# A transformer layer on eight cores: order of the first loads, the place of the modulation's dot products, and dummy matmuls at the start

## The chip, the cores and the metric

One Trainium2 chip, all eight NeuronCores, one launch. Each core computes the layer for one of the eight sequences; nothing passes between cores. The time is that of the device, in microseconds, of the slowest core.

## What is computed

```python
def _layer_norm(x, g, b):
    mu = jnp.mean(x, axis=-1, keepdims=True)
    var = jnp.mean(jnp.square(x - mu), axis=-1, keepdims=True)
    return (x - mu) * jax.lax.rsqrt(var + EPS) * g + b
def _ada_norm(x, cond, g, b, w, bw):
    shift, scale = jnp.split(cond @ w + bw, 2, axis=-1)
    return _layer_norm(x, g, b) * (1.0 + scale[:, None, :]) + shift[:, None, :]
...
h = _ada_norm(x, cond, ln1_g, ln1_b, ada1_w, ada1_b)
q, k, v = (_split_heads(h @ w + b) for w, b in ((wq, bq), (wk, bk), (wv, bv)))
q, k = _apply_rotary(q, sin, cos), _apply_rotary(k, sin, cos)
attn = softmax(where(mask, q @ k.T / sqrt(16), -inf))
x = x + (attn @ v) @ wo + bo
h = _ada_norm(x, cond, ln2_g, ln2_b, ada2_w, ada2_b)
out = x + gelu(h @ ff_w1 + ff_b1, approximate=False) @ ff_w2 + ff_b2
```

(The lines behind the dots are put together from the reference.) Per core: x is 256 x 256 in float32, 16 heads of 16, cond 256 values, the hidden layer 1024 wide.

## The kernel before

Everything is written out by hand, engine by engine, with semaphores; each engine runs its list in order. Rows of the sequence stand on the partitions in two halves (t = 0, 1; TT), channels in two chunks of 128 (c; CC).

**Loads.** SP issues, in order: x's first half, ada of the first norm for scale (256 KB), the constants (identity, rotary table and all small vectors, 93 KB), ada for shift, rows (the q/k bias, 2 KB read for 64 partitions, 128 KB), the q/k weights in two halves, wv, bo, the second norm's ada, w1, w2, wo (L212 to L226). ACT issues x's second half and cond, one KB read for 128 partitions (L333, L334). POOL issues the mask.

**First norm.** DVE takes statistics per half (L424, L428), adds eps (L432), POOL raises to the power -0.5 (inverse_deviation, L242), DVE normalises (norm_rows, L436). TensorE transposes the four blocks (turn_norm, L638). The modulation is folded into one scale and one shift per channel, which lie on the partitions after the transpose. cond @ w is worked out on DVE as products with a running sum, one instruction per chunk (dots, L443, `CUSTOM_DVE_ANT_0`, with an accumulator read behind it). POOL prepares what does not depend on cond (gains, L249 to L255), then multiplies the scale's dots (scales, L261 to L266), and DVE adds the shift's dots (shifts, L449). ACT applies chunk 0 (L343) and DVE chunk 1 (L469) while they copy the transposed rows out of PSUM to hT.

**Q and K.** project_qk runs over four groups g of four heads: eight matmuls (L648; each float32) and one bias matmul (L654), which adds the bias row, split in a rounded high row and a low row, through a pick matrix. The high rows are cast on ACT (L339), the low ones subtracted on DVE (L476). DVE then multiplies by cosine and sine (products), DVE and POOL add (even, odd), and the results are stacked in parts (high_copies, q_low, keys_low, high).

**Then** the first pair of heads is transposed (turn_pair, L667, the first instruction of TensorE behind the four groups), V is projected, and a list by slots runs score maxima (L691), exponentials' scores (L721), products with V (L738), and so on. DVE takes maxima (L508), then dots for the second norm (L569, L573), casts of weights (weights_high, L539), normalises (L527, L529). Behind the output projection come nine dummy matmuls (keep_warm(WARM_NORM), L631), the second norm and the two products of the feed-forward part (L839, L846, L866).

Ten dummy matmuls (128 x 512, bfloat16, L631) run at the very start of TensorE's list, before the first transposes.

Of the kernel before, what the change touches and what calls it, by code (L numbers as in the profile page):

```python
# [58 lines left out]
WARM_START, WARM_NORM = 10, 9  # L59
# [3 lines left out]
def layer_kernel(nc, x_d, cond_d, mask_d, consts_d, ada_d, wqk_d, wv_d, wo_d, w1_d, w2_d, rows_d, bo_d, bff2_d,  # L63
                 out_d):
    ctx = ExitStack()
    with ctx:
# [71 lines left out]
        ps_qk = [bank[n][:, 0:TT * GC] for n in (7, 3, 2, 4)]  # L138
        ps_v = bank[7]
# [70 lines left out]
        def _(sp):  # L210
            xv = x_d.rearrange("(t p) c -> p t c", p=P)
            sp.dma_start(x_sb[:, 0, :], xv[:, 0, :]).then_inc(x_in[0], 16)  # L212
            sp.dma_start(ada[:, 0, 0], ada_d[:, 0, 0]).then_inc(ada_in[0][0], 16)
            sp.dma_start(consts[:], consts_d).then_inc(consts_in, 16)
            sp.dma_start(ada[:, 0, 1], ada_d[:, 0, 1]).then_inc(ada_in[0][1], 16)
            sp.dma_start(rows[:], rows_d.partition_broadcast(LO_ROW + 32)).then_inc(rows_in, 16)
            sp.dma_start(wqk[:, 0:NG // 2], wqk_d[:, 0:NG // 2]).then_inc(wqk_in[0], 16)
            sp.dma_start(wqk[:, NG // 2:NG], wqk_d[:, NG // 2:NG]).then_inc(wqk_in[1], 16)
            sp.dma_start(wv[:], wv_d).then_inc(wv_in, 16)
            sp.dma_start(bo_bc[:], bo_d.partition_broadcast(P)).then_inc(bo_in, 16)  # L220
            for k in range(2):
                sp.dma_start(ada[:, 1, k], ada_d[:, 1, k]).then_inc(ada_in[1][k], 16)
# [11 lines left out]
        def _(pool):  # L234
# [392 lines left out]
        def _(pe):  # L627
# [155 lines left out]
            for g in range(NG):  # L783
                project_qk(g)
# [141 lines left out]
```

## Time and profile before

| | us |
|---|---|
| median of three runs | 74.92 |
| the three runs | 70.31, 74.92, 121.69 |
| span of the profiled execution, slowest core | 67.7 |
| spans of the eight cores | 65.1 to 67.7 |

| engine | busy us | share of the span |
|---|---|---|
| TensorE matmul | 56.4 | 83% |
| VectorE | 43.0 | 63% |
| ScalarE | 28.6 | 42% |
| GpSimd | 28.3 | 42% |

The profile is of one execution, core 6, the slowest. The profiled execution has no time of its own beside its span, which is measured from the first to the last instruction of the core; a run's time has more around it. PE is TensorE, DVE VectorE, ACT ScalarE, POOL GpSimd, SP the engine that only issues transfers. The granted clock is given as a share of 2.4 GHz; 0.50 is 1.2 GHz. A row of the view by windows gives the stretch, its length, then busy time and number of instructions of PE, PEld (weight loads), DVE, ACT and POOL, and behind them the mean granted clock, the busy share of the DMA engines and GB/s.

### The profile page before, as it was taken

What the parts mean: (1) busy time and instruction counts of PE and PEld (TensorE: products, weight loads), DVE (VectorE), ACT (ScalarE), POOL (GpSimd) and SP (SyncE); (2) the same over time, 40 slices, a digit from 0 to 9 for tenths busy, and PEclk for the clock granted to TensorE, in tenths of its full rate; (3) what the DMA queues carried; (4) which work ended last, traced back from release to release, by engine and by line L of the source; (5) the groups of instructions that cost most, each with busy time, mean ns of one, the idle gap of its engine ahead of it and who ended that gap; (6) DMA issues with size and microseconds to landing.
All of it is one profiled execution on the core that took longest, in us unless ns stands there. A gap on an engine that the chain in (4) does not pass through costs nothing.

```text
span 67.7 us, 1131 instructions; the slowest of 8 cores (65.1 to 67.7 us)
## 1 busy us (share of the span) xinstructions
PE 56.4 (83%) x367; PEld 40.5 (60%) x367; DVE 43.0 (63%) x133; ACT 28.6 (42%) x58; POOL 28.3 (42%) x60
## 2 busy tenths in 40 slices
PE   3991014399999999999999999999899699999940
PEld 1320012489779866677766555567363499999930
DVE  4091414836364599778897896869667986991120
ACT  0800003300200247585998799784280909720000
POOL 3242019962062080199898254996009910000000
PEclk9999955555555999999999999999999999999999
DMA  0976996799999200000000000000000000000202
GB/s 0 233 70 149 280 275 211 294 421 372 354 240 73 30 5 0 10 5 0 0 0 0 0 0 0 10 5 0 0 0 0 0 0 0 10 0 0 78 0 78
DMA packets 2710, 5.41 MB, mean 80 GB/s; under 512 B 336, under 2 KB 1360, under 8 KB 2448
## 3 DMA queue, kind: packets, MB, share of 16 engines
q1 hardware_dynamic: 2384, 5.08, 28.1%
q10 hardware_dynamic: 288, 0.26, 1.1%
q8 instruction: 3, 0.05, 0.3%
q14 instruction: 3, 0.02, 0.1%
q0 software_dynamic: 32, 0.00, 0.0%
HBM read 5.08 MB, written 0.26 MB: 79 GB/s over the span
## 4 chain that ended last, share of the span: by engine, by line
PE 67%; DMA 12%; DVE 8%; POOL 2%; ACT 2%; issue 2%; SPq 1%; DVEq 0%; ACTq 0%
DMA consts<-consts_dram 12%; PE bank L648 12%; PE bank L667 11%; PE bank L866 8%; PE bank L691 8%; PE bank L839 6%; PE bank L721 4%; PE bank L738 3%; DVE w2s L539 3%; PE bank L631 3%; PE bank L661 3%; PE bank L846 3%; PE bank L654 3%; PE bank L775 2%; DVE row_max L508 2%
## 5 line engine op out<-in xcount | busy, mean ns | idle before, releaser
L508 DVE TENSOR_REDUCE row_max<-bank 128x2 f32<-128x512 f32 x16 | 10.8, 689 | 2.1 <-PE bank L691 1.7
L648 PE MATMUL bank<-wqk,hT 128*128 128x128 f32 x32 | 8.1, 435 | 1.9 <-ACT hT L343 1.9
L371 ACT ACTIVATE pT<-bank 128x512 f32<-128x512 f32 x16 | 8.9, 604 | 0.7 <-PE bank L721 0.7
L648 PEld LDWEIGHTS bank<-wqk,hT 128*128 128x128 f32 x32 | 7.1, 326 | 3.0 <-issue 3.0
L353 ACT ACTIVATE qkT<-bank 128x512 fp32r<-128x512 f32 x8 | 4.8, 600 | 8.0 <-PE bank L667 7.9
L667 PE MATMUL bank<-consts,stack 128*128 128x128 f32 x48 | 7.9, 287 | 0.1
L631 PE MATMUL bank<-warm 128*128 128x512 bf16 x19 | 6.3, 495 | 1.2 <-DVE warm L451 1.2
L691 PE MATMUL bank<-qkT 64*128 64x256 f32 x32 | 6.8, 322 | 0.1
L328 POOL TENSOR_TENSOR w1s<-w,w1s 128x512 fp32r<-128x512 f32 x4 | 5.2, 1306 | 3.3 <-DVE w1s L539 3.1
L667 PEld LDWEIGHTS bank<-consts,stack 128*128 128x128 f32 x48 | 5.0, 141 | 2.0 <-DVE stack L520 0.7
L691 PEld LDWEIGHTS bank<-qkT 64*128 64x128 f32 x32 | 4.2, 185 | 2.9 <-issue 2.5
L866 PE MATMUL bank<-w2s,gs 128*128 128x256 f32 x48 | 5.8, 281 | 0.0
L443 DVE CUSTOM_DVE_ANT_0 ada_prod<-ada,cond_bc 128x256 f32<-128x256 f32 x8 | 3.1, 422 | 4.2 <-DMA cond_bc<-cond_dram 2.3
L638 PE MATMUL bank<-consts,xn 128*128 128x128 f32 x8 | 2.0, 366 | 4.5 <-DMA consts<-consts_dram 4.4
L866 PEld LDWEIGHTS bank<-w2s,gs 128*128 128x128 f32 x48 | 5.7, 189 | 0.0
L721 PE MATMUL bank<-qmT,qkT 64*128 64x256 f32 x32 | 5.4, 309 | 0.0
L328 POOL TENSOR_TENSOR w2s<-w,w2s 128x512 fp32r<-128x512 f32 x4 | 5.2, 1317 | 0.0
L839 PE MATMUL bank<-h2s,w1s 128*128 128x256 f32 x32 | 4.7, 282 | 0.5 <-ACT h2s L410 0.5
L297 POOL TENSOR_TENSOR stack<-rot,stack 128x128 f32<-128x128 f32 x4 | 2.1, 513 | 7.3 <-DVE stack L496 7.3
L242 POOL TENSOR_TENSOR rstd<-var_eps,minus_half 128x1 f32<-128x1 f32 x4 | 2.2, 559 | 6.4 <-DVE var_eps L432 6.3
L483 DVE TENSOR_TENSOR rcos<-bank,consts 128x256 f32<-128x256 f32 x4 | 1.7, 424 | 5.0 <-PE bank L654 5.0
L738 PE MATMUL bank<-pT,v_ones 128*32 128x256 f32 x64 | 4.9, 388 | 0.0
(93 smaller groups left out, 98.0 us busy)
## 6 DMA issues: line engine op xcount, KB each, us to landing
w<-w_dram SPq DMA_DIRECT2D x2, 1024.0 KB, 13.0
ada<-ada_dram SPq DMA_DIRECT2D x4, 256.0 KB, 9.0
wqk<-wqk_dram SPq DMA_DIRECT2D x2, 256.0 KB, 8.4
wv<-wv_dram SPq DMA_DIRECT2D x1, 256.0 KB, 8.4
wo<-wo_dram SPq DMA_DIRECT2D x1, 256.0 KB, 14.5
out_dram<-x_sb SPq DMA_DIRECT2D x2, 128.0 KB, 1.7
x_sb<-x_dram ACTq DMA_DIRECT2D x1, 128.0 KB, 2.7
x_sb<-x_dram SPq DMA_DIRECT2D x1, 128.0 KB, 2.5
```

The lines of the kernel that those rows point to most:

```text
L328: pool.tensor_tensor(low, w, high.bitcast(F32), ALU.subtract).then_inc(w_lo, 1)
L353: act.activation(qkT[:, n].rearrange("p k s -> p (k s)"), ps_turn[n % 2][:], ACT.Copy).then_inc(pair_ready, 1)
L371: act.activation(pT[:, h % (3 * G4), :, :].rearrange("p t s -> p (t s)"), ps_exp[h][:], ACT.Exp, scale=SCALE).then_inc(exp_done, 1)
L508: dve.tensor_reduce(row_max[:, :, h:h + 1].rearrange("p t a -> p (t a)"), ps_max[h % 2][:].rearrange("p (t n) -> p t n", t=TT), AX_X, ALU. ...
L631: pe.matmul(to[:], warm[:, 0:P], warm[:], start=True, stop=True)
L648: pe.matmul(ps_qk[g][:, t * GC:(t + 1) * GC], hT[:, c, t * P:(t + 1) * P], wqk[:, g, c, :], start=(t == 0 and c == 0), stop=False, skip_gr ...
L667: op = pe.transpose(to[:, t * P:(t + 1) * P], stack[:, t, g, first:first + 2, :].rearrange("p n c -> p (n c)"), ident)
L691: op = pe.matmul(ps_max[h % 2][:, t * S:(t + 1) * S], qkT[r:r + BLK, n, 0, t * P:(t + 1) * P], qkT[r:r + BLK, n, 1, :], start=True, stop=True)
L721: op = pe.matmul(ps_exp[h][:, t * S:(t + 1) * S], qkT[r:r + BLK, n, 1, t * P:(t + 1) * P], qmT[r:r + BLK, n, :], start=True, stop=True)
L738: op = pe.matmul(ps_pv[g][i * VB:(i + 1) * VB, :], v_ones[:, t, h, :], pT[:, h % (3 * G4), t, :], start=(t == 0), stop=(t == TT - 1), skip ...
L839: pe.matmul(ps_f[f % len(ps_f)], w1s[:, lw, c, f * P:(f + 1) * P], h2s[:, 0, c, :], start=(c == 0 and lw == 0), stop=False)
L866: op = pe.matmul(ps_y[t], gs[:, f, la, t * P:(t + 1) * P], w2s[:, lw, f, :], start=(f == 0 and k == 0), stop=(f == FC - 1 and k == 2))
```

## The change

It does the following. SP's list begins with the first norm's ada, shift's part first, then both halves of x; w1 comes ahead of the second norm's ada. The constants go to ACT's list. cond is no longer read 128 times from memory: one row of 1 KB is loaded onto a zeroed tile and a matmul with a pick matrix spreads it over the partitions into PSUM (spread_cond), from where the first norm's dots read it; DVE copies it to SBUF for the second. The q/k bias likewise comes in two rows instead of 64. The dots of the first norm stand behind both norm_rows. The shift's dot starts its sum from the gain, and one instruction per chunk (affine) makes scale and shift; scales and its four POOL instructions are gone, for both norms. The bias rows' high and low part are made on POOL. project_qk runs chunk by chunk instead of half by half, and the bias matmul is a function of its own, called behind each group. Dummy matmuls stand at three more places: 3 behind spread_cond, 13 behind the transposes, 4 behind a wait for ada. Further zeroing of small tiles on DVE comes with it.

The diff's core:

```diff
-WARM_START, WARM_NORM = 10, 9
+WARM_START, WARM_X, WARM_H, WARM_AFF, WARM_NORM = 10, 3, 13, 4, 9
...
+        cond_row, pick_one = g32[:, 0, :], g32[:, 1, 0:P]
...
+        ps_cond = bank[0][:, 0:H]
...
             xv = x_d.rearrange("(t p) c -> p t c", p=P)
-            sp.dma_start(x_sb[:, 0, :], xv[:, 0, :]).then_inc(x_in[0], 16)
-            sp.dma_start(ada[:, 0, 0], ada_d[:, 0, 0]).then_inc(ada_in[0][0], 16)
-            sp.dma_start(consts[:], consts_d).then_inc(consts_in, 16)
-            sp.dma_start(ada[:, 0, 1], ada_d[:, 0, 1]).then_inc(ada_in[0][1], 16)
-            sp.dma_start(rows[:], rows_d.partition_broadcast(LO_ROW + 32)).then_inc(rows_in, 16)
-            sp.dma_start(wqk[:, 0:NG // 2], wqk_d[:, 0:NG // 2]).then_inc(wqk_in[0], 16)
-            sp.dma_start(wqk[:, NG // 2:NG], wqk_d[:, NG // 2:NG]).then_inc(wqk_in[1], 16)
+            for k in (1, 0):
+                sp.dma_start(ada[:, 0, k], ada_d[:, 0, k]).then_inc(ada_in[0][k], 16)
+            for t in range(TT):
+                sp.dma_start(x_sb[:, t, :], xv[:, t, :]).then_inc(x_in[t], 16)
+            for n in range(2):
+                sp.dma_start(wqk[:, n * NG // 2:(n + 1) * NG // 2],
+                             wqk_d[:, n * NG // 2:(n + 1) * NG // 2]).then_inc(wqk_in[n], 16)
             sp.dma_start(wv[:], wv_d).then_inc(wv_in, 16)
             sp.dma_start(bo_bc[:], bo_d.partition_broadcast(P)).then_inc(bo_in, 16)
+            sp.dma_start(w1[:], w1_d).then_inc(w1_in, 16)
             for k in range(2):
                 sp.dma_start(ada[:, 1, k], ada_d[:, 1, k]).then_inc(ada_in[1][k], 16)
-            sp.dma_start(w1[:], w1_d).then_inc(w1_in, 16)
             sp.dma_start(w2[:], w2_d).then_inc(w2_in, 16)
...
-                for k, name in ((0, "g"), (1, "b")):
-                    pool.tensor_tensor(gain[:, n, k, :], one_scale[:, n, :], vec(f"ln{n + 1}_{name}", 0, CC),
+                for to, name in ((base[:, n, 0, :], "g"), (gain[:, n, :], "b")):
+                    pool.tensor_tensor(to, one_scale[:, n, :], vec(f"ln{n + 1}_{name}", 0, CC),
                                        ALU.mult).then_inc(gain_done, 1)
                 pool.wait_ge(gain_done, 3 * n + 2)
-                pool.tensor_tensor(gain[:, n, 1, :], gain[:, n, 1, :], vec(f"ada{n + 1}_b", 0, CC),
+                pool.tensor_tensor(gain[:, n, :], gain[:, n, :], vec(f"ada{n + 1}_b", 0, CC),
                                    ALU.add).then_inc(gain_done, 1)
-
-            def scales(n):
-                pool.wait_ge(dot_done[0], CC * (n + 1))
-                for k, name in ((0, "g"), (1, "b")):
-                    pool.tensor_tensor(scaled[:, n, k, :], ada_dot[:, n, 0, :], vec(f"ln{n + 1}_{name}", 0, CC),
-                                       ALU.mult).then_inc(scaled_done, 1)
-                pool.wait_ge(scaled_done, 2 * (n + 1))
-                pool.wait_ge(gain_done, 3 * (n + 1))
-                pool.tensor_tensor(aff[:, n, 0, :], scaled[:, n, 0, :], gain[:, n, 0, :], ALU.add).then_inc(scale_ready, 1)
-                pool.tensor_tensor(aff_part[:, n, :], scaled[:, n, 1, :], gain[:, n, 1, :], ALU.add).then_inc(scale_ready, 1)
 
             inverse_deviation(0)
             gains(0)
-            scales(0)
...
+            pool.wait_ge(rows_in, 32)
+            pool.tensor_copy(row_parts[:], rows[:]).then_inc(rows_hi, 1)
+            pool.wait_ge(rows_hi, 1)
+            pool.tensor_tensor(row_parts[LO_ROW:, :], rows[LO_ROW:, :], row_parts[LO_ROW:, :].bitcast(F32),
+                               ALU.subtract).then_inc(rows_lo, 1)
+            pool.wait_ge(rows_lo, 1)
...
-                if n == W_PIECES:
-                    scales(1)
...
-            act.dma_start(x_sb[:, 1, :], x_d[P:2 * P, :]).then_inc(x_in[1], 16)
-            act.dma_start(cond_bc[:], cond_d.partition_broadcast(P)).then_inc(cond_in, 16)
+            act.dma_start(consts[:], consts_d).then_inc(consts_in, 16)
+            act.wait_ge(cond_zero, 1)
+            act.dma_start(cond_row[0:1, :], cond_d.unsqueeze(0)).then_inc(cond_in, 16)
+            act.wait_ge(rows_zero, 1)
+            for row in (0, LO_ROW):
+                act.dma_start(rows[row:row + 1, :], rows_d).then_inc(rows_in, 16)
 
             act.wait_ge(spare_set, 1)
             act.activation(spare[:, 1:2], spare[:, 0:1], ACT.Exp)
-            act.wait_ge(rows_in, 16)
-            act.activation(row_parts[:], rows[:], ACT.Copy).then_inc(rows_hi, 1)
-
-            act.wait_ge(aff_ready, 1)
+
+            act.wait_ge(aff_ready[0], 1)
...
-            def dots(n, k):
-                dve.wait_ge(cond_in, 16)
-                dve.wait_ge(ada_in[n][k], 16)
+            def dot(n, k, c, start, to, done):
+                dve.tensor_tensor_reduce(ada_prod[:, k, c, :], ada[:, n, k, c, :], ps_cond if n == 0 else cond_bc[:], 1.0, start,
+                                         ALU.mult, ALU.add, to).then_inc(done, 1)
+
+            def shifts(n):
+
+                dve.wait_ge(cond_spread, 1)
+                dve.wait_ge(gain_done, 3 * (n + 1))
+                dve.wait_ge(ada_in[n][1], 16)
                 for c in range(CC):
-                    dve.tensor_tensor_reduce(ada_prod[:, k, c, :], ada[:, n, k, c, :], cond_bc[:], 1.0, 0.0, ALU.mult, ALU.add,
-                                             ada_dot[:, n, k, c:c + 1]).then_inc(dot_done[k], 1)
-
-            def shifts(n):
-                dve.wait_ge(dot_done[1], CC * (n + 1))
-                dve.wait_ge(scale_ready, 2 * (n + 1))
-                dve.tensor_tensor(aff[:, n, 1, :], aff_part[:, n, :], ada_dot[:, n, 1, :], ALU.add).then_inc(aff_ready, 1)
+                    dot(n, 1, c, gain[:, n, c:c + 1], base[:, n, 1, c:c + 1], shift_dot)
+
+            def affine(n, c):
+
+                dve.wait_ge(ada_in[n][0], 16)
+                dot(n, 0, c, 0.0, ada_dot[:, n, c:c + 1], scale_dot)
+                dve.wait_ge(scale_dot, CC * n + c + 1)
+                dve.wait_ge(shift_dot, CC * n + c + 1)
+                at = VECS[f"ln{n + 1}_g"][0]
+                dve.scalar_tensor_tensor(aff[:, n, :, c], consts[:, at:at + 2 * CC].rearrange("p (k c) -> p k c", k=2)[:, :, c],
+                                         ada_dot[:, n, c:c + 1], base[:, n, :, c], ALU.mult, ALU.add).then_inc(aff_ready[c], 1)
 
             dve.memset(warm[:], 0.0).then_inc(warm_set, 1)
             dve.memset(spare[:, 0:1], 0.0).then_inc(spare_set, 1)
+            dve.memset(cond_row, 0.0).then_inc(cond_zero, 1)
+            dve.memset(rows[:], 0.0).then_inc(rows_zero, 1)
+            dve.memset(pick_one, 0.0).then_inc(pick_zero, 1)
             dve.memset(pick[:].bitcast(F32), 0.0).then_inc(pick_zero, 1)
-            dve.wait_ge(pick_zero, 1)
+            dve.wait_ge(pick_zero, 2)
+            dve.memset(pick_one[0:1, :], 1.0).then_inc(one_set, 1)
...
-            norm_rows(0, 0)
-            dots(0, 0)
-            norm_rows(0, 1)
-            dots(0, 1)
+            for t in range(TT):
+                norm_rows(0, t)
+            dve.wait_ge(cond_spread, 1)
+            dve.tensor_copy(cond_bc[:], ps_cond).then_inc(cond_copied, 1)
             shifts(0)
+            for c in range(CC):
+                affine(0, c)
             dve.wait_ge(xT_done, CC)
-            dve.wait_ge(aff_ready, 1)
+            dve.wait_ge(aff_ready[1], 1)
...
-            dve.wait_ge(rows_hi, 1)
-            dve.tensor_tensor(row_parts[LO_ROW:, :], rows[LO_ROW:, :], row_parts[LO_ROW:, :].bitcast(F32),
-                              ALU.subtract).then_inc(rows_lo, 1)
...
-            dots(1, 0)
+            dve.wait_ge(cond_copied, 1)
+            shifts(1)
             weights_high(3)
             weights_high(4)
             normalise(0)
-            dots(1, 1)
+            affine(1, 0)
             weights_high(5)
             normalise(1)
             weights_high(6)
@@ -579,7 +592,7 @@
             copy_a(0)
             normalise(3)
             copy_a(1)
-            shifts(1)
+            affine(1, 1)
...
-            def project_qk(g):
-                pe.wait_ge(wqk_in[2 * g // NG], 16)
-                for t in range(TT):
-                    for c in range(CC):
-                        if g == 0 and t == 0:
-                            pe.wait_ge(h_ready[c], 1)
-                        pe.matmul(ps_qk[g][:, t * GC:(t + 1) * GC], hT[:, c, t * P:(t + 1) * P], wqk[:, g, c, :],
-                                  start=(t == 0 and c == 0), stop=False, skip_group_check=True)
-
+            def spread_cond():
+                pe.wait_ge(one_set, 1)
+                pe.wait_ge(cond_in, 16)
+                pe.matmul(ps_cond, pick_one, cond_row, start=True, stop=True).then_inc(cond_spread, 1)
+
+            def qk_bias(g):
                 if g == 0:
                     pe.wait_ge(pick_set, 2)
                     pe.wait_ge(rows_lo, 1)
                 pe.matmul(ps_qk[g], pick[:], row_parts[:, g * GC:(g + 1) * GC].unsqueeze(1).to_broadcast([LO_ROW + 32, TT, GC]),
                           start=False, stop=True, skip_group_check=True).then_inc(qk_done, 1)
+
+            def project_qk(g):
+                pe.wait_ge(wqk_in[2 * g // NG], 16)
+                for c in range(CC):
+                    for t in range(TT):
+                        if g == 0 and t == 0:
+                            pe.wait_ge(h_ready[c], 1)
+                        pe.matmul(ps_qk[g][:, t * GC:(t + 1) * GC], hT[:, c, t * P:(t + 1) * P], wqk[:, g, c, :],
+                                  start=(c == 0 and t == 0), stop=False, skip_group_check=True)
...
-            keep_warm(WARM_START, bank[4])
+            keep_warm(WARM_START, bank[1])
+            spread_cond()
+            keep_warm(WARM_X, bank[1])
             pe.wait_ge(consts_in, 16)
             turn_norm(0)
+            keep_warm(WARM_H, bank[1])
+            for n in range(2):
+                pe.wait_ge(ada_in[0][n], 16)
+            keep_warm(WARM_AFF, bank[1])
             for g in range(NG):
                 project_qk(g)
+                qk_bias(g)
```

## Rows read from the trace of the kernel before

**Rows 1.** Spans and mean granted clock of two of the eight cores.

```profile
core 1: 65.2 us, clock 0.995
...
core 6: 67.7 us, clock 0.899
```

**Rows 2.** Chain of waits, core 6: start us, us, what.

```profile
1.64 8.14 DMA consts<-consts_dram
...
11.98 0.17 DVE aff L449
...
12.88 2.05 PE bank L648 x8
...
50.12 1.94 PE bank L631 x9
```

**Rows 3.** Timeline, core 6, TensorE: start us, us, line, operation, [idle before <-releaser].

```profile
9.82 1.11 PE L638 MATMUL bank<-consts,xn 128*128 128x128 f32 x4 [4.44 <-DMA consts<-consts_dram]
...
22.57 0.66 PE L667 MATMUL bank<-consts,stack 128*128 128x128 f32 x4
```

**Rows 4.** Timeline, core 1, TensorE, same columns.

```profile
12.70 2.05 PE L648 MATMUL bank<-wqk,hT 128*128 128x128 f32 x8 [2.06 <-ACT hT L343]
...
18.71 1.16 PE L648 MATMUL bank<-wqk,hT 128*128 128x128 f32 x8
...
20.11 0.66 PE L667 MATMUL bank<-consts,stack 128*128 128x128 f32 x4
```

**Rows 5.** Windows (columns as described under the profile): core 6, then core 7.

```profile
1.00:7.00 6.00, 4.20 (x10) 1.31 (x10) 2.44 (x12) 1.49 (x2) 2.01 (x4) 1.00 0.71 137
7.00:9.00 2.00, 0.00 (x0) 0.00 (x0) 1.11 (x5) 0.00 (x0) 0.00 (x0) 0.85 1.00 279
13.00:15.00 2.00, 2.00 (x9) 1.78 (x9) 1.13 (x3) 0.00 (x0) 1.54 (x5) 0.50 0.99 402
...
1.00:7.00 6.00, 4.45 (x10) 1.35 (x10) 2.44 (x12) 1.49 (x2) 2.01 (x4) 1.00 0.82 119
7.00:9.00 2.00, 0.90 (x3) 0.51 (x4) 1.10 (x5) 0.00 (x0) 0.77 (x3) 1.00 0.96 174
```

**Rows 6.** DMA issues of core 6: KB each, median us from issue to landing.

```profile
x_sb<-x_dram SPq DMA_DIRECT2D x1, 128.0 KB, 2.5
...
cond_bc<-cond_dram ACTq DMA_DIRECT2D x1, 128.0 KB, 6.5
...
consts<-consts_dram SPq DMA_DIRECT2D x1, 93.0 KB, 8.1
...
mask_u<-mask_dram POOLq DMA_DIRECT2D x1, 0.2 KB, 7.9
```

**Rows 7.** Timeline, core 6, DVE and POOL at the first norm.

```profile
3.28 0.43 DVE L424 BATCH_NORM_STATS2 stats<-x_sb 128x6 f32<-128x256 f32 x1 [1.53 <-DMA x_sb<-x_dram]
...
4.87 0.41 DVE L436 TENSOR_SCALAR xn<-x_sb,mv,rstd 128x256 f32<-128x256 f32 x1
...
9.86 0.22 POOL L249 TENSOR_SCALAR one_scale<-consts 128x2 f32<-128x2 f32 x1 [4.37 <-DMA consts<-consts_dram]
...
10.58 0.20 POOL L255 TENSOR_TENSOR gain<-gain,consts 128x2 f32<-128x2 f32 x1
...
10.62 0.43 DVE L443 CUSTOM_DVE_ANT_0 ada_prod<-ada,cond_bc 128x256 f32<-128x256 f32 x1 [1.89 <-DMA ada<-ada_dram]
```

**Rows 8.** Timeline, core 6: POOL's memsets, then DVE at the second norm.

```profile
11.81 0.84 POOL L272 MEMSET stack<- 128x832 f32 x1
...
12.92 0.50 POOL L277 MEMSET v_ones<- 128x480 f32 x1
...
49.73 0.43 DVE L424 BATCH_NORM_STATS2 stats<-bank 128x6 f32<-128x256 f32 x1 [0.63 <-PE bank L775]
```

**Rows 9.** Groups of instructions, core 6: line, operation, shapes, xcount | busy us, mean ns | idle.

```profile
L328 POOL TENSOR_TENSOR w1s<-w,w1s 128x512 fp32r<-128x512 f32 x4 | 5.2, 1306 | 3.3 <-DVE w1s L539 3.1
...
L324 POOL CAST w1s<-w 128x512 fp32r<-128x512 f32 x2 | 1.2, 610 | 0.0
```

More of the change, by code:

```diff
@@ L78, in layer_kernel @@
         ada_prod = sb("ada_prod", [P, 2, CC, H])
-        ada_dot = sb("ada_dot", [P, 2, 2, CC])
+        ada_dot = sb("ada_dot", [P, 2, CC])
         one_scale = sb("one_scale", [P, 2, CC])
-        gain = sb("gain", [P, 2, 2, CC])
-        scaled = sb("scaled", [P, 2, 2, CC])
-        aff_part = sb("aff_part", [P, 2, CC])
+        gain = sb("gain", [P, 2, CC])
+        base = sb("base", [P, 2, 2, CC])
         aff = sb("aff", [P, 2, 2, CC])
@@ L158, in layer_kernel @@
         rows_in, bo_in, bff2_in, mask_in = sem("rows_in"), sem("bo_in"), sem("bff2_in"), sem("mask_in")
+        one_set = sem("one_set")
         warm_set, spare_set, pads_set = sem("warm_set"), sem("spare_set"), sem("pads_set")
-        rows_hi, rows_lo, pick_zero, pick_set = sem("rows_hi"), sem("rows_lo"), sem("pick_zero"), sem("pick_set")
+        cond_zero, rows_zero, rows_hi, rows_lo, pick_zero, pick_set = (
+            sem("cond_zero"), sem("rows_zero"), sem("rows_hi"), sem("rows_lo"), sem("pick_zero"), sem("pick_set"))
+        cond_spread = sem("cond_spread")
         mask_ready, mask_set = sem("mask_ready"), sem("mask_set")
@@ L164, in layer_kernel @@
             sem("xT_done"), [sem("h0_ready"), sem("h1_ready")])
-        one_added, gain_done, dot_done, scaled_done, scale_ready, aff_ready = (
-            sem("one_added"), sem("gain_done"), [sem("scale_dot"), sem("shift_dot")], sem("scaled_done"), sem("scale_ready"),
-            sem("aff_ready"))
+        one_added, gain_done, scale_dot, shift_dot, cond_copied, aff_ready = (
+            sem("one_added"), sem("gain_done"), sem("scale_dot"), sem("shift_dot"), sem("cond_copied"),
+            [sem("aff0_ready"), sem("aff1_ready")])
         qk_done, cos_done, sin_done, even_rotated, odd_rotated = (
@@ L404, in _ @@
             act.activation(spare[:, 1:2], spare[:, 0:1], ACT.Gelu)
-            act.wait_ge(aff_ready, 2)
+            act.wait_ge(aff_ready[0], 2)
             for to, done in ((h2s[:, 0, 0], h2_hi[0]), (h2[:, 0], h2_ready[0])):
@@ L592, in _ @@
                 norm_rows(1, t)
+            dve.wait_ge(aff_ready[1], 2)
             for to, done in ((h2s[:, 0, 1], h2_hi[1]), (h2[:, 1], h2_ready[1])):
```

## The prediction

> **What bounds the kernel now.** I read the cores first. The slowest, core 6, spans 67.7 us, core 1 65.2; the mean granted clocks differ too, 0.899 against 0.995 [rows 1]. Then the chain of waits of core 6: a transfer (constants) until 9.8 us, small work of POOL, DVE and ACT until 12.9, and from there TensorE with hardly a gap to the end [rows 2]. The first q/k group, eight matmuls L648, takes 2.05 us on core 6 [rows 2]. Core 1's first takes 2.05 as well, but its fourth 1.16 [rows 4]. Granted clock 0.50 (the 1.2 GHz level) stands over core 6's stretch 13 to 15 with TensorE busy throughout [rows 5]. So the four groups run mostly at 1.2 GHz on the slow cores, and cores differ in when 2.4 GHz returns. (Core 1 has no row with 0.50 there; the duration decides.)
>
> The transposes of the first head pair (the first L667 row) start at 22.57 on core 6 and 20.11 on core 1 [rows 3, 4]. From there to the end it is 45.1 us on both (67.7 - 22.57, 65.2 - 20.11). Everything behind this point is TensorE's own pace, and cores differ only ahead of it. That gives the frame: span = time of the first L667 + 45.1. Core 1 ran its fourth group at full clock directly ahead of it and has no longer tail, so DVE keeps up with full-clock groups too.
>
> No time of the profiled execution by itself is given. The fastest run, 70.31, lies 2.6 over the span 67.7. I take span + 2.6 as its time and predict against 70.3; the median shown, 74.92, is 6.6% above that and holds a disturbance that I do not model.
>
> **x behind the modulation weights.** Now x lands first (2.5 us after issue), cond after 6.5, constants after 8.1 [rows 6]. With the change 512 KB of ada stand before x on SP's queue and 93 KB of constants run beside them from ACT's: with x's 256 KB and the small rows 866 KB must land. Lower end: 128 KB landed 2.5 us after the issue at 0.73 [rows 6], the other 738 KB at the 402 GB/s of 13 to 15 us [rows 5] take 1.8: x is complete at 5.1. Upper end: the rates as they are. Core 6 moved 137 GB/s x 6 us = 822 KB until 7.0, and the rest at 279 GB/s makes 7.2. Core 7 moved 714 KB, and 152 KB more at 174 GB/s make 7.9 [rows 5]. The slowest core counts and the bytes are nearly those of before; but two broadcasts (cond, 128 KB, and rows, 128 KB) are gone from that stretch and two small loads take their place. I take 7.4, near the upper end.
>
> The Trainium skill (DMA: Bandwidth & Descriptors, section Issuing engines are not separate DMA queues) says that transfers issued by different engines share the same 16 DMA engines and that a second issuer saves issue time only. That speaks against any gain from the constants on ACT's queue; by it the bytes add up as above, and the row on cond, 6.5 us on ACT's queue for 128 KB, agrees.
>
> **cond.** TensorE's list now waits for it ahead of the transposes. It is 1 KB, issued by ACT behind the constants, about 1.6 us in. The nearest rows are x, 2.5 us from issue to landing, and the mask, 0.2 KB and 7.9 us [rows 6]: 4.1 or 9.5. At 9.5 its matmul (about 0.4), three dummies (0.65) and four transposes instead of two come ahead of the other dummies: +1.3. At 4.1 the first ten dummies hide it. The mask went in 128 pieces from POOL, cond goes in one, so I take hidden.
>
> **From x to hT.** x's second half at 7.4: statistics to normalised rows takes 2.0 us by core 6's first half (3.28 to the end of the first L436, 4.87 + 0.41) [rows 7], so 9.4. If both halves land together it is 2.7, 0.7 more. POOL: 0.8 of DVE's small work and 0.6 of inverse deviation until 8.8 (both lie inside those 2.0), then the gains 0.92 (9.86 to 10.78) [rows 7], 9.8. DVE: copy of cond_bc 0.35, then at 9.8 two shift dots (0.43 each [rows 7], overlapping by some 0.08), 10.5; the scale dot 0.43, the affine instruction 0.17 and hops make 0.7: 11.2; from the end of L449 by ACT's hT to TensorE it takes 0.73 today (12.15 to 12.88) [rows 2]: 11.9. The second chunk's affine is done at 11.9 too, and DVE's hT, about as long as ACT's, ends near 12.5. The old chain behind the last dot (scales on POOL, shift on DVE) is removed, but the dots now stand behind the normalised rows; what the shorter chain saves stays under the next item.
>
> **Dummy matmuls.** A full-clock one costs 0.216 (nine in 1.94, [rows 2]), one at 1.2 GHz about 0.43 (ten in 4.45 with the last one's tail, [rows 5], core 7). Behind the transposes (9.4, 0.1 to start, 0.3 for two, half of the four in 0.66 of [rows 3]: 9.8) stand 13 + 4 = 17: 3.7 us, until 13.45. hT is ready at 12.5, so at full clock about 0.9 us of dummies lie on the path. At 1.2 GHz all 17 take 7.3. The first burst shows the clock rising inside ten dummies on core 6 (4.20) and not inside them on core 7 (4.45) [rows 5]: 0.25 saved is 1.2 of them fast, so it rose some 3.7 us after their start. With the transposes counted from 9.5, such a rise leaves eight of the 17 slow: +1.7. None fast is +3.6, no slow one 0. Started cold I take 1.8. The gap that makes them cold: today TensorE idles 4.4 us until 9.82 on core 6 [rows 3], and the mean clock of 7 to 9 us is 0.85 and later 0.50 [rows 5]. With the change cond's matmul and three dummies fill a part, and x's first transposes come about 8.9, so the gap is some 2 us, and the 17 dummies follow. I take warm.
>
> **The four groups.** At full clock 1.16, and 1.40 with its bias matmul (18.71 to 20.11, [rows 4]): 5.6 instead of core 6's 9.7 (12.88 to 22.57). That is -4.1. Each bias matmul stays behind its group. It waits for the low rows, now on POOL: gains end 9.8, memsets 1.6 (11.81 to 13.42) [rows 8], a cast of 0.61, a subtraction of 1.31, both by POOL's rows of the same width [rows 9]: 13.3, and the first bias matmul is due at 13.45 + 1.1, so the cover is 1.2 us. Without it each us late counts in full.
>
> **Second norm.** The last dot and its affine instruction (0.7 for the 0.16 of L449) now stand right ahead of the second statistics, where DVE idled 0.63 [rows 8]: 0 to +0.1. One dot (0.35) leaves DVE's busy stretch ahead of the heads' normalisation: 0 to -0.2. POOL loses four small operations, none of them in the chain of waits there: 0. The second norm's ada, now behind w1, is used only behind the last maximum, which w1 has to be there for as well: hidden. If it were not, each us late would hold DVE ahead of the heads' normalisation.
>
> **Sum.** Start of the groups 12.88 -> 13.45, +0.6; groups -4.1; rest 0: 67.7 - 3.5 = 64.2, first L667 at 19.1. Plus 2.6: 66.7 us, 5% under 70.3. Bounds of the sum: x between 5.1 and 7.9 gives -2.3 and +0.5, the norm chain up to +0.7, cond up to +1.3, a cold start +1.8 (to 2.9), the second norm -0.2 to +0.1.
>
> **Rivals.**
> 1. Forecast (0.50): groups at full clock, x near 7.4; 65.3 to 67.6.
> 2. Fast loads (0.20): the slow start (137 GB/s until 7 us against 402 later, [rows 5]) comes from the broadcasts and vanishes; x at 5.1 to 6.0 gives 64.4 to 65.3. For it: cond and rows read one short piece again and again in just this stretch. Against: ada's own packets share it. The Trainium skill (DMA: Bandwidth & Descriptors, Anatomy of one DMA) gives 2.0 us and bytes over 436 GB/s: x at 4.7 and a time of 64.0, an estimate; the constants, landed 8.1 us after issue, disagree with such a law here.
> 3. Cold dummies (0.12): the gap takes the clock away and the 17 dummies, on the path, win it back: 66.7 + 1.8 = 68.5.
> 4. No change (0.12): x at about 9 to 10.5 and a cold start; the groups start at 16.9 to 18.4 and so give back the 4.1: 70.1 to 71.7.
> 5. Slower (0.06): x lands like the load that stood behind 512 KB and the broadcasts, core 6's second ada, which DVE got at 10.6 [rows 7] (a core with slower loads later still). Starting cold, every us counts: from x at 10.6 on the time is over 71.7, at 11.5 72.6.
>
> **Numbers.** A measurement of this kernel tells about 2% from no change. Rivals 1 to 3 lie more than 2% under 70.3 (68.9): faster 0.82; within 0.12; slower 0.06. The range goes from rival 2's end to the lower part of rival 4: 64.2 to 70.5.
>
> **What would show it.** x's landing and the first statistics at 6.5 to 8 us; the first q/k group 1.16 and not 2.05; groups starting at once behind the last dummy, not behind ACT; the pitch 1.40; first L667 at about 19; 45.1 behind it. Wrong would be: x after 9, cond after it, dummies at 0.43 behind the transposes, a bias matmul waiting for POOL, or the tail growing.

## The result, and the profile after

The changed kernel is slower: 73.17 us median (72.31 to 73.97, 22 runs) against 71.8 for the kernel before (22 runs, the three shown above among them). The ratio of the two is 1.040, with an interval of 1.031 to 1.048; it leaves out executions that were disturbed (one die at a lower clock, or well above the fastest of the same kernel); with all of them in, the medians are 1.9% apart. The profiled execution took 73.03. Forecast were 66.7, in a range that ended at 70.5.

The cores (span, mean granted clock), the same view as [rows 1]:

```profile
core 1: 71.3 us, clock 0.910
...
core 5: 66.8 us, clock 0.974
```

Timeline of core 1, the slowest, TensorE (columns as in [rows 3]):

```profile
1.18 4.33 PE L645 MATMUL bank<-warm 128*128 128x512 bf16 x10 [1.18 <-DVE warm L461]
8.22 0.75 PE L659 MATMUL bank<-g 128*128 128x256 f32 x2 [2.71 <-DMA g<-cond_dram]
8.76 1.49 PE L645 MATMUL bank<-warm 128*128 128x512 bf16 x3
13.43 1.25 PE L652 MATMUL bank<-consts,xn 128*128 128x128 f32 x4 [3.18 <-DVE xn L436]
14.47 6.04 PE L645 MATMUL bank<-warm 128*128 128x512 bf16 x17
20.34 1.05 PE L674 MATMUL bank<-wqk,hT 128*128 128x128 f32 x8
21.33 0.38 PE L665 MATMUL bank<-row_parts,pick 64*128 64x256 f32 x1
21.64 1.16 PE L674 MATMUL bank<-wqk,hT 128*128 128x128 f32 x8
...
25.84 0.66 PE L687 MATMUL bank<-consts,stack 128*128 128x128 f32 x4
```

Its DVE, where [rows 7] had x's statistics at 3.28:

```profile
11.28 0.43 DVE L424 BATCH_NORM_STATS2 stats<-x_sb 128x6 f32<-128x256 f32 x1 [8.43 <-DMA x_sb<-x_dram]
...
12.03 0.41 DVE L424 BATCH_NORM_STATS2 stats<-x_sb 128x6 f32<-128x256 f32 x1
...
13.52 0.41 DVE L436 TENSOR_SCALAR xn<-x_sb,mv,rstd 128x256 f32<-128x256 f32 x1 [0.24 <-POOL rstd L246]
...
14.54 0.48 DVE L440 CUSTOM_DVE_ANT_0 ada_prod<-ada,bank,gain 128x256 f32<-128x256 f32 x1 [0.28 <-issue]
...
16.74 0.55 DVE L485 TENSOR_SCALAR hT<-bank,aff 128x256 f32<-128x256 f32 x1
```

Windows of core 1 (columns as in [rows 5]), and DMA issues of the page (as in [rows 6]):

```profile
1.00:7.00 6.00, 4.33 (x10) 1.34 (x10) 1.64 (x9) 1.49 (x2) 0.89 (x2) 1.00 0.77 100
7.00:9.00 2.00, 0.78 (x3) 0.55 (x4) 0.00 (x0) 0.00 (x0) 0.00 (x0) 0.92 0.71 183
9.00:11.00 2.00, 1.25 (x3) 0.15 (x1) 0.00 (x0) 0.00 (x0) 0.00 (x0) 0.50 0.84 216
...
64.00:66.80 2.80, 2.80 (x24) 2.80 (x23) 0.51 (x2) 0.00 (x0) 0.00 (x0) 0.84 0.00 0
```

```profile
ada<-ada_dram SPq DMA_DIRECT2D x4, 256.0 KB, 8.4
...
x_sb<-x_dram SPq DMA_DIRECT2D x2, 128.0 KB, 9.6
```

The four groups run at full clock, as the change intends: 1.05 and 1.16 us, 5.5 from 20.34 to 25.84, where core 6 of before needed 9.7. But they start at 20.3 instead of 12.9. DVE waits 8.43 us for x, which lands 9.6 us after its issue (2.5 before, [rows 6]). All that time TensorE does little, loses its clock (0.50 from 9 us on), and runs the 17 dummies of after in 5.9 us (14.47 to 20.34) although hT is ready at 17.3. The tail, 71.3 - 25.84 = 45.5, is nearly as before. Over the eight cores x's first statistics start at 7.8 to 11.3, the groups at 16.5 to 20.4.

My sum against this, on the slowest core (span 64.2 forecast, 71.3 found):

| term | forecast | found | us more |
|---|---|---|---|
| x complete (statistics start) | 7.4 | 11.28 | 3.9 |
| from there to the start of the dummies | 2.4 | 3.19 | 0.8 |
| 17 dummies until the first group | 3.65 | 5.87 | 2.2 |
| four groups with bias | 5.6 | 5.5 | -0.1 |
| tail | 45.1 | 45.5 | 0.4 |

The last digit is rounded; the sum is 7.1. Around the span this execution has 73.03 - 71.3 = 1.7 us, not my 2.6, so the time is off by 6.3. In every execution on record that has both numbers, of either kernel, the time lies 1.7 to 1.9 us above the longest span; the profiled execution of before, with 67.7, therefore took about 69.5 (an estimate), and I had joined its span to the time of another run.

### The profile page after: what moved, and what is told of

The parts are those of the page before. It is cut to its first block, busy times and chain, and to the rows that moved or that the text cites. A ratio compares the mean times of both kernels' runs of the same rounds, so it can differ in the third digit from the quotient of the medians.

```text
span 71.3 us, 1178 instructions; the slowest of 8 cores (66.8 to 71.3 us)
## 1 busy us (share of the span) xinstructions
PE 60.7 (85%) x389; PEld 40.4 (57%) x389; DVE 44.9 (63%) x139; ACT 28.0 (39%) x57; POOL 27.5 (39%) x54
## 4 chain that ended last, share of the span: by engine, by line
PE 66%; DMA 14%; DVE 13%; issue 2%; ACT 1%; SPq 1%; ACTq 0%
DMA x_sb<-x_dram 14%; PE bank L645 11%; PE bank L687 10%; PE bank L893 9%; PE bank L711 7%; PE bank L674 6%; PE bank L866 6%; PE bank L681 3%; PE bank L873 3%; DVE w2s L551 3%; PE bank L741 2%; PE bank L758 2%; PE bank L652 2%; PE bank L795 2%; DVE row_max L520 2%; PE bank L665 2%
## 5 line engine op out<-in xcount | busy, mean ns | idle before, releaser
L645 PE MATMUL bank<-warm 128*128 128x512 bf16 x39 | 14.0, 528 | 1.2 <-DVE warm L461 1.2
L645 PEld LDWEIGHTS bank<-warm 128*128 128x128 bf16 x39 | 4.9, 128 | 8.3 <-issue 5.5
L687 PE MATMUL bank<-consts,stack 128*128 128x128 f32 x48 | 7.9, 287 | 0.1
L246 POOL TENSOR_TENSOR rstd<-var_eps,minus_half 128x1 f32<-128x1 f32 x4 | 2.2, 558 | 14.7 <-DVE var_eps L432 14.6
L893 PE MATMUL bank<-w2s,gs 128*128 128x256 f32 x48 | 6.3, 296 | 0.0
L893 PEld LDWEIGHTS bank<-w2s,gs 128*128 128x128 f32 x48 | 6.2, 208 | 0.0
L687 PEld LDWEIGHTS bank<-consts,stack 128*128 128x128 f32 x48 | 5.0, 140 | 2.0 <-DVE stack L532 0.7
L424 DVE BATCH_NORM_STATS2 stats<-x_sb 128x6 f32<-128x256 f32 x2 | 0.8, 422 | 8.4 <-DMA x_sb<-x_dram 8.4
L343 ACT ACTIVATE hT<-bank,aff 128x256 f32<-128x256 f32 x1 | 0.6, 564 | 11.9 <-DVE aff L458 11.9
L674 PE MATMUL bank<-wqk,hT 128*128 128x128 f32 x32 | 4.5, 284 | 0.0
## 6 DMA issues: line engine op xcount, KB each, us to landing
w<-w_dram SPq DMA_DIRECT2D x2, 1024.0 KB, 10.5
wqk<-wqk_dram SPq DMA_DIRECT2D x2, 256.0 KB, 10.2
```

What stands on the lines that cost most here:

```text
L645: pe.matmul(to[:], warm[:, 0:P], warm[:], start=True, stop=True)
L674: pe.matmul(ps_qk[g][:, t * GC:(t + 1) * GC], hT[:, c, t * P:(t + 1) * P], wqk[:, g, c, :], start=(c == 0 and t == 0), stop=False, skip_gr ...
L687: op = pe.transpose(to[:, t * P:(t + 1) * P], stack[:, t, g, first:first + 2, :].rearrange("p n c -> p (n c)"), ident)
L893: op = pe.matmul(ps_y[t], gs[:, f, la, t * P:(t + 1) * P], w2s[:, lw, f, :], start=(f == 0 and k == 0), stop=(f == FC - 1 and k == 2))
```

## The experiments

The experiments ran in three groups, each beside its own runs of the kernel before:

- x first, both runs without dummies, and contiguous weights in the changed kernel: before took 71.47 (69.36 to 73.95, 13 runs);
- order alone, the broadcasts put back, and both remedies: 73.46 (70.50 to 73.96, 7 runs);
- dummies from the start, the two other places of x, and contiguous weights in the kernel before: 72.12 (70.24 to 72.61, 7 runs).

The medians of the same kernel differ by 2 us between the groups, the lowest times by 1.1. So differences across groups, and those with the changed kernel's own 22 runs (72.31 to 73.97), are to be read with that reserve; where the medians of few runs mislead, the lowest times stand beside them.

**x first.** The two loops at the head of SP's list change places:

```diff
-            for k in (1, 0):
-                sp.dma_start(ada[:, 0, k], ...)
             for t in range(TT):
                 sp.dma_start(x_sb[:, t, :], xv[:, t, :])...
+            for k in (1, 0):
+                sp.dma_start(ada[:, 0, k], ...)
```

> The changed kernel with one thing undone: SP issues x's two halves first and the modulation weights behind them; everything else, the dummies too, as changed. Theory A (x's place in the queue is what costs): x lands near 3.4 us as before, the normalised rows are done near 6, the 13 dummies run right behind the first burst at full clock, the modulation weights land at 9 to 11 and hT 1.5 to 2 us behind them; first L687 near 19, span 64 to 65, time 66 to 67, 5 to 8% under the kernel before. Rival B (the dummies are what costs, wherever x stands): the dummies still end after hT by 2 us or more and the time stays at 71 or above.

68.86 us (66.86 to 69.53, 5 runs), ratio 0.962 to before [0.946, 0.977]. The two lowest, 66.86 and 67.03, are what theory A gave (66 to 67); the median is not. x's statistics start at 3.1 to 3.7 on all cores. Timeline of core 0, TensorE, and DVE's first statistics and last wait:

```profile
6.63 3.97 PE L645 MATMUL bank<-warm 128*128 128x512 bf16 x17
12.05 1.16 PE L674 MATMUL bank<-wqk,hT 128*128 128x128 f32 x8 [1.46 <-DMA wqk<-wqk_dram]
...
17.65 0.66 PE L687 MATMUL bank<-consts,stack 128*128 128x128 f32 x4
```

```profile
3.54 0.43 DVE L424 BATCH_NORM_STATS2 stats<-x_sb 128x6 f32<-128x256 f32 x1 [0.69 <-DMA x_sb<-x_dram]
...
9.54 0.42 DVE L440 CUSTOM_DVE_ANT_0 ada_prod<-ada,bank 128x256 f32<-128x256 f32 x1 [1.85 <-DMA ada<-ada_dram]
```

So the same kernel with this one order undone beats both. The modulation weights, now second, are awaited by DVE until 9.5 to 11.9 us. The dummies do not cover all of that: on seven cores TensorE waits 0.6 to 2.6 us behind the first 13. On core 6 it then runs the first groups at half speed, while core 1, which waited longest (2.55), ran its first in 1.27; why core 6 alone fell is open. Core 6, in the same execution:

```profile
7.62 2.97 PE L645 MATMUL bank<-warm 128*128 128x512 bf16 x13
11.95 1.04 PE L645 MATMUL bank<-warm 128*128 128x512 bf16 x4 [1.36 <-DMA ada<-ada_dram]
13.65 2.04 PE L674 MATMUL bank<-wqk,hT 128*128 128x128 f32 x8 [0.67 <-ACT hT L343]
```

**No dummies behind the transposes**, in the changed kernel and with x first:

```diff
-WARM_START, WARM_X, WARM_H, WARM_AFF, WARM_NORM = 10, 3, 13, 4, 9
+WARM_START, WARM_X, WARM_H, WARM_AFF, WARM_NORM = 10, 3, 0, 0, 9
```

> The changed kernel without the 13 and the 4 dummies behind the transposes; loads as changed, x behind the weights. Theory A (they lie on the path for 3 us but pay for it with the clock): the four groups start near 17.3 instead of 20.3 on the slowest core but at 1.2 GHz, 2.05 to 2.5 us a group until the clock rises, first L687 at 23.5 to 27, time 71.5 to 74.5, within 2% of the changed kernel. Rival B (they only cost): the groups run at full clock anyhow, first L687 near 23, time 70.

> x first and no 17 dummies: both changes of the first two runs. Theory A (the dummies are worth the clock once x is early): TensorE idles from about 7 to hT's 12 to 13 us, the groups start at 1.2 GHz, first L687 at 20 to 22.5, time 68.5 to 70.5, 2 to 4 us above the run with x first and dummies. Rival B (dummies do not matter): same as the run with x first.

73.63 us (72.3 to 74.83) with the changed order: as with the dummies. With x first 69.75 (68.96 to 70.88). In the first the groups start at 13.9 to 17.4 but cold; L687 comes at 21.7 to 25.8 against 22.0 to 25.9, so late and cold the dummies cost what they give. Its slowest core, 7:

```profile
17.43 2.05 PE L674 MATMUL bank<-wqk,hT 128*128 128x128 f32 x8 [2.11 <-ACT hT L343]
...
25.77 0.66 PE L687 MATMUL bank<-consts,stack 128*128 128x128 f32 x4
```

With x first every core's first group takes 2.05 without dummies, and L687 comes at 19.6 to 23.0 instead of 17.6 to 19.8 (22.3 on the cold core 6): there they are worth 2.5 us on the mean of the cores, the cold core 6 counted. By the times it is 0.9 for the medians (69.75 against 68.86) and 2.1 for the lowest (68.96 against 66.86).

**Dummies from the start**, the changed order kept:

```diff
+WARM_START, WARM_X, WARM_H, WARM_AFF, WARM_NORM = 30, 13, 13, 4, 9
```

> Edit: the changed kernel with 30 dummy matmuls instead of 10 at the start and 13 instead of 3 behind the conditioning matmul, so that TensorE is busy until about 12.5 us while x is on its way. Theory A (the 17 dummies before the groups took 5 to 6.2 us instead of 3.65 because TensorE had idled since 5.5 us and lost its clock): they take 3.65 us, the groups start 2 us earlier on the cores where x comes last, 69 us of span, 71 of time. Rival (the clock falls through some other cause, such as the load of all eight cores, whatever TensorE does): they take 5 to 6 us as before and the time stays at 73.

70.37 us (70.18 to 70.67), 2.8 under the changed kernel, in another group, but every run lies 1.6 us or more under the lowest of its 22. It is no faster than the lowest times of before beside it (70.24). x is as late as ever (9.3 to 11.3). Core 3:

```profile
9.87 2.97 PE L645 MATMUL bank<-warm 128*128 128x512 bf16 x13
13.20 0.41 PE L652 MATMUL bank<-consts,xn 128*128 128x128 f32 x2 [0.36 <-DVE xn L436]
13.96 0.44 PE L652 MATMUL bank<-consts,xn 128*128 128x128 f32 x2 [0.36 <-DVE xn L436]
14.24 3.83 PE L645 MATMUL bank<-warm 128*128 128x512 bf16 x17
17.91 1.05 PE L674 MATMUL bank<-wqk,hT 128*128 128x128 f32 x8
...
23.41 0.66 PE L687 MATMUL bank<-consts,stack 128*128 128x128 f32 x4
```

The granted clock is 1.00 from 5 to 18 us, the 17 dummies take 3.83, and from x's statistics (11.05) to L687 it is 12.4 us against 14.6 on core 1 of the changed kernel (12.1 to 13.0 on the eight cores). My sum had 19.1 - 7.4 = 11.7, and 0.7 more where both halves land together: 12.4. So behind x the sum holds once TensorE comes to it warm.

**Order alone.** The kernel before, with SP's list as in the changed kernel and the constants on ACT's:

> Edit: the kernel before, with one part of the change alone: both halves of the modulation weights, then both halves of x on the first queue, the constants on ScalarE's queue. Broadcasts and the rest stay as before. Theory A (the place of x is what made the change slower): x's statistics at 9 to 11 us instead of 4.9, everything behind shifts; the gain of the other parts is absent, so the span is 2 to 4 us longer than before's, 70 to 72, time 73 to 76. Theory B (the order is harmless and the late x is an effect of the other parts): span 67 to 68.5, time as before.

74.31 us (73.57 to 75.47) against 73.46 (70.50 to 73.96) beside it. The medians are only 1.2% apart, too little to tell, the lowest times 4%. The profiled spans reach 72.3, against 67.7 before. Core 0, DVE and TensorE:

```profile
11.21 0.43 DVE L424 BATCH_NORM_STATS2 stats<-x_sb 128x6 f32<-128x256 f32 x1 [9.45 <-DMA x_sb<-x_dram]
```

```profile
16.55 2.05 PE L648 MATMUL bank<-wqk,hT 128*128 128x128 f32 x8 [1.57 <-ACT hT L343]
...
26.58 1.11 PE L667 MATMUL bank<-consts,stack 128*128 128x128 f32 x4
```

x at 8.7 to 11.4 and L667 at up to 26.6 come with the order alone, the broadcasts still there.

**How much stands ahead of x, and where.** x between the two halves of the weights; and x on ACT's queue, ahead of the constants, while SP issues the weights first:

> Edit: the changed kernel, with x between the two 256 KB halves of the modulation weights instead of behind both. A dose of what I hold to be the cause: x's statistics at 3.1 to 3.9 us with nothing ahead, at 7.8 to 11.3 with 512 KB ahead. If each 256 KB costs x alike, they come at 6 to 7.5 us here and the time is 70 to 71. If the first 256 KB costs nothing, because the first transfers run at 250 GB/s or more and the rate falls only later, they come at 4 to 5 and the time is 69; if the slow stretch behind the first 3.5 us takes whatever comes second, at 7.5 to 9 and 71 to 72.

> Edit: the changed kernel, but x's halves are issued by ScalarE ahead of the constants, while SyncE issues the modulation weights first as in the changed kernel. Theory A (each engine's queue is worked in its own order, and two queues are served side by side): x's statistics at 3.5 to 5.5 us, as the half of x in the kernel before that ScalarE issued; time 68.5 to 70. Rival (all transfers share the engines, and 512 KB issued at the same moment hold x up wherever it is issued): x at 7 to 10, time 71 to 73.

| ahead of x on its queue | first half, 8 cores | second half | time |
|---|---|---|---|
| nothing | 3.1 to 3.7 | 3.9 to 5.3 | 68.86 |
| 256 KB | 5.4 to 8.1 | 8.0 to 10.4 | 70.88 |
| 512 KB | 7.8 to 11.3 | 9.2 to 12.0 | 73.17 |
| nothing, but 512 KB beside it (ACT's queue) | 5.3 to 8.5 | 9.3 to 10.5 | 71.81 |

By the medians of the first half's statistics (3.5, 6.2 and 10.6 us) the first 256 KB ahead cost x 2.7 us and the second 4.5: the dose counts, but not alike. Another queue helps the first half only in part and the second hardly; the side by side of queues that I called theory A there failed. By the Trainium skill (DMA: Bandwidth & Descriptors, Issuing engines are not separate DMA queues) the engines that issue share the same 16 DMA engines; the last line agrees.

The time in that last line is not x's alone. cond and the constants stand behind x there and arrive late too, and on five cores the transposes start 0.9 to 2.3 us behind the normalised rows. On the slowest, core 6, those are done at 11.7:

```profile
11.05 1.19 PE L658 MATMUL bank<-g 128*128 128x256 f32 x2 [5.42 <-DMA g<-cond_dram]
...
13.96 1.12 PE L651 MATMUL bank<-consts,xn 128*128 128x128 f32 x4 [0.44 <-DMA consts<-consts_dram]
```

**Contiguous weights.** In DRAM a partition's pieces of the four transfers stand together, so each transfer reads 2 KB of every 8 KB. The edit makes each transfer one block, those of the second norm too; first in the changed kernel, then in the kernel before:

```diff
-                sp.dma_start(ada[:, 0, k], ada_d[:, 0, k])...
+                sp.dma_start(ada[:, 0, k], ada_d[0, k])...
...
-    ada = ada.reshape(P, 2, 2, CC, H)[:, :, ::-1]
+    ada = ada.reshape(P, 2, 2, CC, H)[:, :, ::-1].transpose(1, 2, 0, 3, 4)
```

> The changed kernel with the modulation weights laid out in DRAM so that each 256 KB transfer reads one contiguous piece; before, each partition's 2 KB stood 8 KB apart. Same bytes, same order, same sizes per partition. Theory C (the slow first loads come from that stride): rates of 3 to 9 us double, x complete at 5.5 to 7.5 on the slowest core instead of 11.3, time 67 to 70. Rival D (they come from all cores loading at once at the start, whatever is loaded): x complete at 9 to 11.5 as in the changed kernel, time 72.5 to 74.

> Edit: the kernel before with one thing changed, the modulation weights laid out so that each 256 KB transfer reads one contiguous block. If the layout slows the first stretch as such (theory A), the last dot products of the first norm, at 10.2 to 11.6 us in the kernel before, come 1 to 2 us earlier, the groups start as much earlier (still half clocked, 2.05 us), and the time is 1 to 2 us shorter. If it only mattered in the changed kernel because x stood behind those transfers, the time is that of before within 0.7 us.

In the changed kernel 70.14 us (69.59 to 71.56, 10 runs), ratio 1.001 to before [0.993, 1.008], some 3 us under the changed kernel. x comes at 7.0 to 7.7 and 8.0 to 9.8; core 0:

```profile
7.25 0.43 DVE L424 BATCH_NORM_STATS2 stats<-x_sb 128x6 f32<-128x256 f32 x1 [4.40 <-DMA x_sb<-x_dram]
...
9.15 0.43 DVE L424 BATCH_NORM_STATS2 stats<-x_sb 128x6 f32<-128x256 f32 x1 [1.06 <-DMA x_sb<-x_dram]
```

The cores moved more from the start, 155 to 168 GB/s from 1 to 7 us on the eight cores against 96 to 168 in the changed kernel, on the mean 160 against 124. That is not the doubling of theory C, and x complete at 8.0 to 9.8 lies between the two expectations. So the layout is a part of what makes x late; undoing the order is worth about twice as much (0.962 against 1.001, from 1.040).

In the kernel before 69.76 (69.33 to 69.96) against 72.12 (70.24 to 72.61): 2.4 less by the medians, 0.9 (1.3%) by the lowest times, though every run lies under every run beside it. But the second dots there start at 9.2 to 12.2, against 10.2 to 11.6, so the profile of this one execution does not show the gain that the time shows. That the layout costs time is measured in the changed order; in the old order how much it costs, and by which way, stays open.

**The broadcasts put back**, x first: a read of cond for 128 partitions on ACT's queue, and of the bias rows for 64 on SP's, into room that is not read.

> Edit: x first, and beside the small copies of the conditioning row and of the bias rows the two partition broadcasts of the kernel before are issued as well, on the queues where they stood (128 KB and 128 KB, into room that is not read). If the broadcasts slow the first loads, as my rival 2 had it: the dot products end 0.6 us later or more than with x first alone (256 KB at some 400 GB/s), the first score transposes follow as much later, and the time is 0.6 us or more longer. If they are hidden: dot products end at 12 us as before, same span within 0.3 us.

69.07 us (68.61 to 71.24). DVE on core 4, the slowest, and TensorE on core 7, whose normalised rows are done at 7.64:

```profile
8.81 0.43 DVE L430 BATCH_NORM_STATS2 stats<-x_sb 128x6 f32<-128x256 f32 x1 [4.51 <-DMA x_sb<-x_dram]
...
14.27 0.48 DVE L446 CUSTOM_DVE_ANT_0 ada_prod<-ada,bank,gain 128x256 f32<-128x256 f32 x1 [3.11 <-DMA ada<-ada_dram]
```

```profile
8.42 1.19 PE L665 MATMUL bank<-g 128*128 128x256 f32 x2 [3.44 <-DMA g<-cond_dram]
```

They do not hold up the weights on most cores (the last dots start at 10.7 to 12.4, on core 4 at 15.7, against 10.1 to 13.3), but x's second half, 5.1 to 8.8 instead of 3.9 to 5.3, and on cores 0, 3 and 7 the small load of cond, for which the transposes wait. The groups start 1.4 us later on the mean of the cores. So the broadcasts do cost, in the first loads as my rival 2 had it, but mostly by another way than the dots that I had named. As this kernel and x first ran in different groups, the two times are not compared.

**Both remedies**, x first and contiguous weights; then with 20 dummies instead of 13 behind the transposes:

> Edit: x's two halves issued ahead of the first norm's modulation weights, and those weights laid out so that each 256 KB transfer reads one contiguous block. Theory A (x's landing was the missed term, and it is late because of the bytes issued ahead of it; the strided layout slows the whole first stretch): both gains show, but they do not add up, since the strided rows stand behind x now: x's statistics at 3 to 4 us, the dot products end at 10 to 11 instead of 12, the first score transposes at 16.5 to 17.5, span 61.5 to 62.5, time 64 to 66. Theory B (the layout helped the changed kernel only by letting x through sooner): no better than with x first alone, dot products until 12, span 62.4 to 62.9.

> Edit: x first, contiguous modulation weights, and 20 dummy matmuls instead of 13 behind the transposes. Theory A: with x at 3 to 4 us the 13 dummies end at 9.6 and TensorE then waits up to 1.5 us for the modulation weights, on some cores with the clock lost (core 6 of the x-first run paid 2.05 us a group instead of 1.16). Seven more at 0.213 us cover 1.5 us: no core falls cold, and the time is that of 13 dummies or up to 1 us less. Rival: the seven lie on the path, and it is 0.5 to 1.5 us longer.

65.45 us (64.99 to 66.59) and 65.99 (65.06 to 68.01), against 73.46 beside them (70.5 to 73.96): 11% and 10% shorter by the medians, 8% by the lowest times, and every run under every run of before. x first alone, in another group, had 66.86 as its lowest and L687 at 17.6 to 19.8 (22.3 on the cold core); with the contiguous weights it comes at 16.3 to 18.8. So both gains show, as theory A had it. The slowest core of the first, 4:

```profile
7.21 2.97 PE L645 MATMUL bank<-warm 128*128 128x512 bf16 x13
11.39 1.04 PE L645 MATMUL bank<-warm 128*128 128x512 bf16 x4 [1.21 <-DMA ada<-ada_dram]
13.10 1.27 PE L674 MATMUL bank<-wqk,hT 128*128 128x128 f32 x8 [0.68 <-ACT hT L343]
...
18.82 0.66 PE L687 MATMUL bank<-consts,stack 128*128 128x128 f32 x4
```

With 20 no core waits for the weights and all eight spans are 62.8 to 63.2 (61.3 to 63.6 with 13), but the dummies then lie on the path of every core. The two times cannot be told apart.

## Why the prediction was wrong

**The step that failed is the landing of x** (7.4 forecast, bounds 5.1 to 7.9; 11.28 on the slowest core). I summed the bytes issued up to x, 866 KB, and divided by the rates of before. (Those KB are of 1024 bytes; in the thousands of bytes of the GB/s they are 887.) Two things are wrong in that. The rate: core 1 moved 100 GB/s until 7 us, not 137, so 600; the remaining 287 at 183 GB/s make 8.6. And the order: until 11.0 it had moved 600 + 366 + 432 = 1398, over 500 more than was issued up to x, and x was not complete. On each of the eight cores 1150 or more had moved before x was. So later transfers must have moved bytes while pieces of x were still out; this is concluded from the byte counts, no row shows the pieces themselves. That is worth the other 2.7 us. The Trainium skill (DMA: Bandwidth & Descriptors, section Two DMAs through the same engine are not ordered) states that nothing orders transfers across the 16 DMA engines; the more than 500 thousand bytes moved in excess agree. The trace of before had it already: core 6 had moved 822 + 558 = 1380 thousand bytes by 9.0 [rows 5], yet DVE got the second part of the weights, behind some 1 MB of issued loads, only at 10.6 [rows 7]. That row stood in my rival 5 as the worst case with 0.06. It was the nearest row there is, a load with some 480 KB ahead of it on its queue, and should have been the estimate. That order and amount decide x's landing is shown both ways: by undoing the order, by the order alone, and by 256 KB in place of 512. Rivals 4 and 5 together describe what came: x at 10.6 or later, cold dummies, over 71.7.

**The second failed step is "I take warm".** I took x's lateness and the idle gap as separate; but every us that x is late lengthens the gap. TensorE had 7.9 us between 5.5 and 13.4 with some 2 us of work in them, and the clock was at 0.50 when the dummies came: 5.87 instead of 3.65, 2.2 more (my cold price was 1.8). With TensorE kept busy and x just as late they took 3.83; that run shows that the idle time costs the clock here.

**Smaller terms.** The 2.6 us from span to time were 1.7 to 1.9 in every execution that has both numbers; that put 0.9 on the forecast, and by luck towards the result. The norm chain took 2.65 and not 2.0, since both halves landed together (my 0.7 in the bounds). cond landed at 8.2 on core 1, late as the mask had been [rows 6]; x came later still, so it cost nothing. No bias matmul waited for POOL.

**What held.** Groups of 1.16 at a pitch of 1.40 and starting directly behind the last dummy; 44.7 to 45.9 us from the first head pair's transposes to the end in every profile read; everything between x and L687 in the warm case, 12.4 on the core shown. Rival 2 (the slow start comes from the broadcasts) was wrong as put: without them core 1 moved 100 GB/s until 7 us, where cores 6 and 7 of before had 137 and 119 (all eight: 96 to 168 against 119 to 143). The formula of the Trainium skill beside it (DMA: Bandwidth & Descriptors, Anatomy of one DMA) is fitted to transfers that GpSimd issues; it had x, issued by SP, at 4.7, and x came at 11.28.

## To carry to other kernels

Load first what starts the longest chain: here x feeds statistics, a power, a normalisation and transposes, the weights feed a few short dots at its end. Take a load's landing from the row of a load with as much issued ahead of it, not from bytes over a rate. Dummy matmuls keep a clock that is there; behind a wait that already took it they run at half speed on the critical path, and with x this late the kernel took the same time with 17 of them and with none; so place them through the wait, and see first what ends it.

## What I had not expected of the hardware

- The start was slow in every order tried: in no run read did a core move more than 184 GB/s on the mean of 1 to 7 us, where 402 came later [rows 5]. With x first and contiguous weights core 4 moved 290 GB/s from 2 to 3 us, then nearly nothing until 5; the weights were issued by 2.5 us and DVE had the first of them at 10.87. From 4 to 5 us the even cores moved 0 to 19 GB/s, the odd ones 49 to 156. What fills that gap is open. Windows of core 4:

```profile
2.00:3.00 1.00, 1.00 (x4) 0.43 (x3) 0.69 (x5) 0.47 (x1) 0.11 (x1) 1.00 0.88 290
3.00:4.00 1.00, 1.00 (x4) 0.30 (x3) 0.68 (x3) 0.99 (x2) 0.00 (x0) 1.00 0.14 46
4.00:5.00 1.00, 1.00 (x4) 0.30 (x3) 0.92 (x5) 0.03 (x1) 0.66 (x2) 1.00 0.41 19
```

- 2 KB pieces 8 KB apart cost some 2.8 us (1.040 against 1.001 of the time before) against the same pieces side by side, in a kernel that moves 512 KB of them first of all (another 512 KB, loaded later, changed with them).
- 1 KB of cond, issued at 1.4 us, let its matmul start only at 5.1 to 8.2 us on the eight cores of the changed kernel, and at 8.6 to 12.4 where x and the constants stood ahead of it on ACT's queue.
- Late in the changed kernel the granted clock of cores 0 to 3 was 0.81 to 0.84 (64 to 66.8 us) and that of cores 4 to 7 1.00. Core 1 had TensorE busy throughout, which goes with its 0.4 us of longer tail: the tails are 45.2 to 45.5 on the first four cores and 44.8 to 45.0 on the others.
